# The gate's two fills in the bank of the attention outputs, and beats of tails and slot work moved by one or two

### Which function is being tuned?

```python
h = mamba_tok(x)                       # embedding, 2 layers of: h + mamba(rmsnorm(h))
h = h + mamba(layernorm(h))            # the third selective scan
h = h + experts(layernorm(h))          # 3 attention experts with a gate
h = h + attention(layernorm(h))        # 12 heads of 16
h = h + mlp(layernorm(h))              # 192 -> 768 -> 192

# in a mamba layer: 384 channels, 16 states
h_t = exp(delta_t * A) * h_{t-1} + delta_t * B_t * u_t ;  y_t = sum_n(h_t * C_t) + u_t * D

# the gate of the experts
gate = softmax(relu(x @ Wg1 + bg1) @ Wg2 + bg2)     # 192 -> 32 -> 3
top_w, top_i = top_k(gate, 2); top_w = softmax(top_w)
ys[e] = masked_softmax(q_e @ k_e.T) @ v_e           # each weighted by w_e, then @ Wp + bp
```

### Which lines change?

The first gate fill (matmul to 32 rows) and the second (logits, 12 columns) are written to `outputs` in place of the side banks, with out_full and out_free counted two further per tail. The beats of the last SEED, NEXT_ROWS, STORE, the middle TOP, both TOP_EXP, EV and its copies, QC, AV_OVER, the first YT, the fourth Q, the second HPROJ, the first HID and the second FFN move by one or two.

```diff
--- before.py
+++ after.py
@@ -29,7 +29,7 @@
 
 Y = (2, 3, 4)
 
-SEED = (2, 3, 4)
+SEED = (2, 3, 5)
 OUT = (5, 6)
 RES = (6, 8)
 STAT = (8, 9)
@@ -39,9 +39,9 @@
 
 GATES, GATES_COPY = (24, 28, 32), (25, 29, 33)
 SILU = 22
-NEXT_ROWS = 19
+NEXT_ROWS = 21
 XPROJ, XCOPY = 23, 24
-STORE = 25
+STORE = 27
 DT, DT_COPY = (26, 27, 29), (27, 28, 30)
 
 SOFT = (30, 33, 39)
@@ -51,18 +51,18 @@
 TAIL0 = 11
 T_STAT, T_VAR, T_ROOT, T_STEP, T_X, T_TURN, T_TURNED = (0, 1), 2, 3, 4, 5, (5, 6), (6, 7)
 EX, HE, ML = 0, 41, 107
-GATE, GATE_COPY, GATE2, TOP, TOP_EXP = 8, 9, 10, (11, 13, 17), (12, 16)
+GATE, GATE_COPY, GATE2, TOP, TOP_EXP = 8, 9, 10, (11, 14, 17), (13, 15)
 QK, QK_COPY = (12, 13, 14, 15), (13, 14, 15, 16)
-EV, EV_COPY, QC = (10, 12), (12, 13), 16
+EV, EV_COPY, QC = (9, 10), (10, 12), 17
 UNIT, H_UNIT = 3, 3
-SCORE, LEAST, EXPS, PT, PT_COPY, AV, AV_OVER = 18, 19, 20, 24, 25, 26, 28
-YT, YT_COPY, PROJ, PROJ_ADD = (35, 36), (36, 38), (39, 40), (40, 41)
-Q, Q_COPY = (7, 8, 9, 10, 12, 14), (8, 9, 10, 12, 13, 15)
+SCORE, LEAST, EXPS, PT, PT_COPY, AV, AV_OVER = 18, 19, 20, 24, 25, 26, 27
+YT, YT_COPY, PROJ, PROJ_ADD = (34, 36), (36, 38), (39, 40), (40, 41)
+Q, Q_COPY = (7, 8, 9, 11, 12, 14), (8, 9, 10, 12, 13, 15)
 V, V_COPY = (14, 15), (15, 16)
 H_SCORE, H_LEAST, H_EXPS, H_PT, H_PT_COPY, H_AV, H_AV_OVER = 16, 17, 18, 21, 22, 23, 25
-HYT, HYT_COPY, HPROJ, HPROJ_ADD = (60, 61), (61, 62), (63, 64), (65, 66)
-HID, HID_COPY, GELU = (9, 10, 12, 13, 14, 16), (10, 11, 13, 14, 15, 17), 18
-FFN, FFN_ADD, OUTPUT = (19, 20), (23, 24), 25
+HYT, HYT_COPY, HPROJ, HPROJ_ADD = (60, 61), (61, 62), (63, 65), (65, 66)
+HID, HID_COPY, GELU = (8, 10, 12, 13, 14, 16), (10, 11, 13, 14, 15, 17), 18
+FFN, FFN_ADD, OUTPUT = (19, 21), (23, 24), 25
 
 
 def upto(i, per, k):
@@ -118,7 +118,7 @@
     TAIL_UNITS = E + H
 
     TOGETHER = H // 2
-    OUTPUTS = E + H // TOGETHER
+    OUTPUTS = 2 + E + H // TOGETHER
 
     places = {"first": {}, "loop": {}, "last": {}}
     fills = {"first": 0, "loop": 0, "last": 0}
@@ -490,7 +490,7 @@
                     ins.then_inc(filled, 1)
                 a = units(beat, at_av, count)
                 if a is not None:
-                    x, at_once = (a, 1) if count == E else (E + a // TOGETHER, TOGETHER)
+                    x, at_once = (2 + a, 1) if count == E else (2 + E + a // TOGETHER, TOGETHER)
                     if not numbering:
                         values = [name + ("v" if count == E else "v1", p) for p in range(2)] if a == 0 else []
                         for x_, value in last_in_banks(part, i, [name + ("pT", t0 + a)] + values):
@@ -509,14 +509,20 @@
             def experts(name, beat, t):
                 norm_turned(name, 0, beat, t)
                 if beat == GATE:
-                    from_xT(name + ("gate", 0), t_xT, lambda k: gate1_w[:, k, :], 32, turned(name, 0))
+                    if not numbering:
+                        for x, value in last_in_banks(part, i, turned(name, 0)):
+                            pe.wait_ge(free[x], value)
+                    pe.wait_ge(out_free, upto(i, 2 * OUTPUTS, t * OUTPUTS + 1))
+                    for k in range(CH):
+                        ins = pe.matmul(outputs[0:32, :], gate1_w[:, k, :], t_xT[0:KC, k, :], start=k == 0, stop=k == CH - 1)
+                    ins.then_inc(out_full, 1)
                 if beat == GATE2:
-                    tile, filled = fill(name + ("gate", 1), [name + ("gate", 0)])
+                    pe.wait_ge(out_free, upto(i, 2 * OUTPUTS, t * OUTPUTS + 2))
                     for b in range(SEQS):
-                        to = tile[:, b * E:(b + 1) * E]
+                        to = outputs[:, b * E:(b + 1) * E]
                         pe.matmul(to, g1[:, b * T:(b + 1) * T], gate2_w[:, :], start=True, stop=False)
                         ins = pe.matmul(to, ones[:, :], gate2_b[:, :], start=False, stop=True)
-                    ins.then_inc(filled, 1)
+                    ins.then_inc(out_full, 1)
                 if beat in QK:
                     m = QK.index(beat)
                     first, parts_ = ((0, P), (C, P), (P, HD), (C + P, HD))[m]
@@ -538,7 +544,7 @@
 
                 attend(name, beat, t, E, SCORE, PT, AV, scores, HD + 1, 0)
                 if beat in YT:
-                    pe.wait_ge(out_free, upto(i, 2 * OUTPUTS, t * OUTPUTS + E + 1))
+                    pe.wait_ge(out_free, upto(i, 2 * OUTPUTS, t * OUTPUTS + 2 + E + 1))
                     turn(name + ("yT", YT.index(beat)), mixed)
                 if beat in PROJ:
                     p = PROJ.index(beat)
@@ -990,7 +996,8 @@
             def experts(name, beat, t):
                 norm_turned(name, 0, beat, t)
                 if beat == GATE_COPY:
-                    copy(name + ("gate", 0), g1, 32, ACT.Relu, bias=gate1_b[:, 0:1])
+                    act.wait_ge(out_full, upto(i, 2 * OUTPUTS, t * OUTPUTS + 1))
+                    act.activation(g1, outputs[0:32, :], ACT.Relu, bias=gate1_b[:, 0:1]).then_inc(out_free, 1)
                 if beat in TOP_EXP:
                     x = TOP_EXP.index(beat)
                     act.wait_ge(top_in, upto(i, 2 * 2, t * 2 + x + 1))
@@ -1192,7 +1199,7 @@
                     if weights_ is not None:
                         sums = outputs[:, 0:SEQS * (width + 1)].rearrange("p (b c) -> p b c", b=SEQS)
                         over = rden[:, a, :]
-                        dve.wait_ge(out_full, upto(i, 2 * OUTPUTS, t * OUTPUTS + a + 1))
+                        dve.wait_ge(out_full, upto(i, 2 * OUTPUTS, t * OUTPUTS + 2 + a + 1))
                         link(dve.reciprocal(over, sums[:, :, width]))
                         over = coef[:, a, :]
                         if a == 0:
@@ -1204,7 +1211,7 @@
                         half = a // TOGETHER
                         sums = outputs[:, 0:TOGETHER * SEQS * (width + 1)].rearrange("p (a b c) -> p a b c", a=TOGETHER, b=SEQS)
                         to = mixed[:, :, half * TOGETHER * width:(half + 1) * TOGETHER * width].rearrange("p b (a c) -> p a b c", c=width)
-                        dve.wait_ge(out_full, upto(i, 2 * OUTPUTS, t * OUTPUTS + E + half + 1))
+                        dve.wait_ge(out_full, upto(i, 2 * OUTPUTS, t * OUTPUTS + 2 + E + half + 1))
                         link(dve.reciprocal(rdens[:, :, :], sums[:, :, :, width]))
                         dve.tensor_tensor(to, sums[:, :, :, 0:width], rdens[:, :, :].unsqueeze(3).broadcast_to([P, TOGETHER, SEQS, width]),
                                           ALU.mult).then_inc(out_free, 1)
@@ -1225,11 +1232,11 @@
                     return x.unsqueeze(2).broadcast_to([P, SEQS, E])
 
                 if beat == TOP[0]:
-                    tile, freed = take(name + ("gate", 1))
-                    logits = tile[:, 0:SEQS * E].rearrange("p (b e) -> p b e", e=E)
+                    dve.wait_ge(out_full, upto(i, 2 * OUTPUTS, t * OUTPUTS + 2))
+                    logits = outputs[:, 0:SEQS * E].rearrange("p (b e) -> p b e", e=E)
                     link(dve.tensor_reduce(most, logits, AX.X, ALU.max))
-                    dve.tensor_tensor(shifted, logits, spread(most), ALU.subtract).then_inc(freed, 1)
-                    emptied(name + ("gate", 1))
+                    dve.tensor_tensor(shifted, logits, spread(most), ALU.subtract).then_inc(out_free, 1)
+                    dve.wait_ge(out_free, upto(i, 2 * OUTPUTS, t * OUTPUTS + 3))
                     dve.sem_inc(top_in, 1)
                 if beat == TOP[1]:
                     dve.wait_ge(top_out, upto(i, 2 * 2, t * 2 + 1))
```

### Where does the old version spend its time?

How to read it: one execution, slowest core, us unless ns; L and a number is a source line. 1 busy time by engine, 2 the same in 40 slices (tenths; PEclk the granted TensorE clock), 3 DMA queues, 4 the chain that set the end, 5 groups by cost and what they waited for, 6 DMA issues and landing times. The chain is left out here.

```text
span 12174.9 us, 153265 instructions
## 1 busy us (share of the span) xinstructions
PE 10120.2 (83%) x33042; PEld 5283.5 (43%) x33042; DVE 9171.8 (75%) x12055; ACT 7224.2 (59%) x12941; POOL 9878.7 (81%) x9216
## 2 busy tenths in 40 slices
PE   5788888888888888888888888888888888888887
PEld 2244444443444444444444444434444444444446
DVE  6777877777777777777878777777777777778771
ACT  4556565655666566666565666656665666665653
POOL 6988888878888888887888888788888888878870
PEclk8899999999999999999999999999999999999996
DMA  3222222222222222222222222222222222222220
GB/s 80 80 73 70 75 71 71 72 69 74 70 73 72 70 71 73 72 74 66 75 70 73 73 70 73 68 74 71 72 72 70 72 73 72 74 66 75 69 68 3
DMA packets 493046, 855.55 MB, mean 70 GB/s; under 512 B 71002, under 2 KB 92224, under 8 KB 492000
## 3 DMA queue, kind: packets, MB, share of 16 engines
q1 hardware_dynamic: 485472, 830.98, 23.0%
q0 software_dynamic: 6528, 13.38, 0.7%
HBM read 825.20 MB, written 18.94 MB: 69 GB/s over the span
## 5 line engine op out<-in xcount | busy, mean ns | idle before, releaser
L726 POOL TENSOR_TENSOR state<-w,bw 128x512 f32<-128x512 f32 x4611 | 5796.8, 1271 | 142.9 <-PE y_sum L434 107.9
L434 PE MATMUL y_sum<-state,ident 128*128 128x512 f32 x9216 | 5000.2, 650 | 427.5 <-POOL state L734 278.5
L734 POOL TENSOR_TENSOR state<-state,cw 128x512 f32<-128x512 f32 x3072 | 3907.7, 1272 | 1340.0 <-DVE state L1096 1338.6
L869 ACT ACTIVATE dA<-delta,decay 128x512 f32<-128x512 f32 x4610 | 3171.5, 690 | 2722.7 <-DVE state L1096 1591.5
L1096 DVE TENSOR_TENSOR_SCAN state<-dA,state 128x512 f32<-128x512 f32 x3072 | 3658.5, 1211 | 587.7 <-ACT dA L869 557.8
L434 PEld LDWEIGHTS y_sum<-state,ident 128*128 128x128 f32 x9216 | 1682.3, 205 | 1933.3 <-issue 1155.2
L1096 DVE TENSOR_TENSOR_SCAN dA<-dA,state 128x512 f32<-128x512 f32 x1536 | 1866.1, 1215 | 238.0 <-ACT dA L869 204.1
L409 PE MATMUL side<-xT,in_w 96*128 96x512 f32 x2328 | 1216.3, 648 | 224.3 <-DVE u L1161 138.2
L1106 DVE TENSOR_TENSOR state<-dA,cw 128x512 f32<-128x512 f32 x1536 | 1063.0, 692 | 160.7 <-DVE dA L1096 0.5
L1188 DVE TENSOR_REDUCE least<-side 128x4 f32<-128x512 f32 x480 | 329.8, 687 | 842.5 <-PE side L562 787.7
L1161 DVE SCALAR_TENSOR_TENSOR u<-side,conv_w,u 128x508 f32<-128x508 f32 (+2 forms) x873 | 647.5, 742 | 376.5 <-ACT u L933 355.9
(11 more groups left out here) (160 smaller groups left out, 10908.6 us busy)
## 6 DMA issues: line engine op xcount, KB each, us to landing
bw<-bc_dram SPq DMA_DIRECT2D x1539, 256.0 KB, 3.2
cw<-bc_dram SPq DMA_DIRECT2D x1537, 256.0 KB, 3.2
out_dram<-ht SPq DMA_DIRECT2D x32, 384.0 KB, 2.8
bc_dram<-x_dbl SPq DMA_DIRECT2D x97, 64.0 KB, 1.6
fetched<-in_emb_dram,rows_now POOLq DMA_INDIRECT x136, 3.5
in_w<-in_in_w_dram SPq DMA_DIRECT2D x1, 1152.0 KB
in_w<-in_in_w_dram SPq DMA_DIRECT2D x1, 576.0 KB
out_w<-in_out_w_dram SPq DMA_DIRECT2D x1, 576.0 KB
```

The lines of the kernel that those rows point to most:

```text
L434: pe.matmul(y_sum[m][:, :], ident[:, :], state[n % HRS][:, m, :], start=False, stop=n == NS - 1, skip_group_check=True).then_inc(summed, 1)
L726: pool.tensor_tensor(state[n % HRS][:, m, :], w[s][:, m, :], bw[row % ROWS][:, :], ALU.mult).then_inc(in_ready, 1)
L734: pool.tensor_tensor(state[n % HRS][:, m, :], state[n % HRS][:, m, :], cw[row % ROWS][:, :], ALU.mult).then_inc(weighed, 1)
L869: act.activation(decays_bank(k, ("scan", x))[:, :], delta[s][:, m, :], ACT.Exp, scale=decay[:, l, m, n:n + 1]).then_inc(exp_ready, 1)
```

### How long did it take before?

| what | value |
|---|---|
| time, median of 3 | 12189.17 us (12187.38 to 12189.84) |
| profiled execution, time | 12176.7 us |
| its span | 12174.9 us |
| mean granted clock of TensorE | 0.917 |
| PE busy | 10120.2 us (83%) |
| POOL busy | 9878.7 us (81%) |
| DVE busy | 9171.8 us (75%) |
| ACT busy | 7224.2 us (59%) |
| PEld busy | 5283.5 us (43%) |

### Did it help?

About level: a run takes 0.49% more time than it did.

The changed kernel took 12244.4 us (median, 12241.73 to 12257.78) beside 12187.62 us for the kernel before (12186.35 to 12189.84). The ratio is 1.0049, 95% interval 1.0036 to 1.0062: slower by 57 us, where 44 us less was forecast. The profiled execution took 12257.78 us, 13 us over the median; its span is 12256.0 us at a mean granted clock of 0.910 (0.917 before). The profiled execution of the kernel before took 12176.7 us, 11 us under its median, so the two profiles lie 81 us apart and not 57.

A forecast was written before the change was run, and what follows sets the result against it. A pipeline with no engine full, where POOL and DVE wait for each other and stalls are partly absorbed. 47 us of waits plus perhaps 40 from freed banks, about half counting, give 44 us: 12189 to about 12145, range 12060 to 12215.

The forecast's parts named there:

- what is added: no work: Per tail: no work added, two fewer fills in the side banks, and a later gate result release that nobody waits for.
- The gate's turns in the side banks are removed, so a wait of 12 us goes: Second gate fill's weight load, in half of the tails: its wait for a VectorE reader, 12.1 us in all, goes.
- VectorE's wait for the logits shrinks by 20 us, as the first values fill moves ahead of the gate: VectorE's wait for the gate matmuls, 49.2 us with 15.5 at the end: 20 of the other 34 us go.
- The wait for the exponential halves: First gate exponential and its reader, one beat further from the Silu passes: 15 of VectorE's 30 us wait go.
- The strongest way to the other side: Two-bank order puts score tiles behind slower readers: 0.1 us on each of 480 units, about 12235; slower by over 0.2%: 0.15.
- Banks freed earlier are worth some 40 us, of which half counts: First values copy before the Silu passes frees a bank some 4 us earlier: perhaps 40 us, about half reaching the end.

### Why was the prediction wrong?

The kernel became 57 us slower, 12244 us, where 44 us less was forecast; the time lies above the whole range (12060 to 12215). The step that failed is "what is added: no work": the moved beats were priced at nothing, and two changes of order among them cost more than everything else gained. The gate's new bank is not among the causes: alone, with every beat as before, it took 12188.0 us. The first cause is the MLP's second output fill, moved from beat 20 to 21 of its part of the tail: with it put back alone the changed kernel took 12206 us in place of 12244, and moved alone in the kernel before it took 12245 in place of 12187. The second is the group around the gate (values fills, gate steps, and QC, the convolution that the experts put on q): with it put back as well the kernel took 12140 us. The rest of the change, so left, is 49 us faster than the kernel before; taken off in this order, the two cost 38 and 66 us on top of it.

*The gate's turns in the side banks are removed, so a wait of 12 us goes.* The step failed. With the gate's move alone the kernel took 12188.0 us, ratio 1.0001. The row of 12.1 us for VectorE had gone, and a row of 12.1 us for issue, 16 times too, stood in its place. The forecast took a wait named in the profile for the only thing that held the load back.

*VectorE's wait for the logits shrinks by 20 us, as the first values fill moves ahead of the gate.* It grew from 49.2 to 92.5 us. The change issues the first values fill between the gate's two fills and not ahead of both; with the values fills back in their beats the wait was 49.2 us again. The forecast counted the move's gain, a bank freed some 4 us sooner, and not that the eight matmuls now stand ahead of the logits on the same engine. The gain was in part passed on, too. In the changed kernel the first values copy comes at once, but the second fill now ends while ScalarE is at its two Silu passes, and it is this one's copy that stands behind them, some 2 us (matmuls to 694.10 us, copy at 696.11):

```profile
687.40 1.49 PE L419 MATMUL side<-ev_w,t_xT 97*128 97x195 f32 x8
...
688.93 0.49 ACT L980 ACTIVATE vv<-side 128x390 f32<-128x390 f32 x1 [1.13 <-PE side L419]
...
691.55 2.55 PE L419 MATMUL side<-ev_w,t_xT 97*128 97x195 f32 x8
...
696.11 0.47 ACT L980 ACTIVATE vv<-side 128x390 f32<-128x390 f32 x1
```

*The wait for the exponential halves.* It was 30.2 us and became 60.4, and 33.5 with the MLP's fill put back. The exponential and its reader moved together by one beat, which keeps their distance; more than that the forecast had no row for. Why the MLP's fill bears on it stays open.

*What is added: no work.* True, by the instruction counts, and it is the step that cost the most. The forecast priced the moves around the gate alone and never placed the MLP's fill and QC among the other instructions of their beat. The MLP's fill falls in slot 4 in the same beat as the last gate projection, which is issued first; with two banks in strict turn it thereby takes the bank that the first residual add has yet to read. TensorE waited 52.2 us for that add (15 times 3.5 us), VectorE's wait for the MLP's matmuls went from 119.1 to 196.2 us, and slot 4 lost 3.0 us in every round, 45 us in 15. Issued in the same late beat but ahead of the projection, slot 4 took 117.3 us (117.5 before, 120.4 changed): the order did it. The total then was 12221 us, 14 us over the kernel with the fill put back, a difference outside slot 4 that stays open, as does why the fill cost 38 us in one kernel and 59 in the other. The Trainium skill, in Perfetto Trace Analysis, Optimization Strategy, says that the same gap repeating over a stretch can mean that there is not enough PSUM for the next tile. The trace has such a gap, 3.5 us once a round in front of a bank that was not free; no run tried a third bank, and a swap of two fills was enough to remove it.

QC left a gap of VectorE for a place on the path: late alone, it took the 12140 us kernel to 12254 us. Slot 2 took 126.0 us with QC late and 122.6 or 122.7 with it early, whether or not the gate's steps were moved. How the 66 us split between QC and the moves of values and gate has no single answer, as they depend on each other: QC costs 113 us with the others in their old beats and 24 us with them moved. A part of this is seen: late and with the gate's second exponential in its old beat, VectorE waited 66.8 us for that exponential, and 3.5 us with the gate and values moved, the exponential one beat earlier among them.

*The strongest way to the other side was a shifted bank order that puts score tiles behind slower readers, to 12235 us.* The kind of cause was right, a fill behind a slower reader, but the place was not: the scores' wait was 787.7 and is 789.4 us. The shift from the two missing fills cost nothing when made alone (12188.0 us); the swap came from a moved beat. That the time is only 9 us off is luck.

*Banks freed earlier are worth some 40 us, of which half counts.* The changed kernel without its two bad orders is 49 us faster, but no run assigns this: it is neither the gate's bank (12188.0 us) nor, by the runs, the earlier reading of the attention output (12206 us with it, 12216 without, intervals overlapping, in a kernel that still had QC late). By the profiles it lies in slot 1 (2.6 us a round less) and slot 2 (3.4 us less), and slot 5 takes 2.2 us more. What is left are the seed, the next rows, the store, one q projection and single fills of the heads and the MLP, which were not run apart.

The lower granted clock (0.917 to 0.910) does not explain the loss: with the MLP's fill put back it was 0.919 and the kernel still 20 us slower than before, and with QC alone late it was 0.916, about that of the kernel before, at 12254 us. Whether the clock has a small part in the other 38 us was not separated, but slot 4's 3.0 us arise at one beat, within a wait.

### What carries over to other kernels?

Where tables of beats set the order, look for each moved entry at what else stands in its new beat on the same engine, and in every slot that it falls in; with banks in strict turn, a swap of two fills changes whose reader each of them waits for. A named wait is worth what it holds back only if nothing else would hold the same instruction: try the removal alone before counting it. A kernel of repeated stretches is best compared stretch by stretch and beat by beat, which led here to one beat of slot 4; look at the sums as well as the medians. And a change of a dozen order constants is a sum of gains and losses of the same size that do not add, so take it apart before keeping or dropping it whole: here 57 us slower hid a version 49 us faster.

### What did the runs show of the hardware that was not expected?

The experts' convolution of q is three operations on VectorE, the first on 64x512 elements and the other two on 64x508. In the changed kernel they took 0.54, 0.74 and 0.74 us in all 32 tails, and none of them ran beside a product on POOL. In the 12140 us kernel, where they come a beat earlier, they took 1.28, 1.64 and 1.64 us in 15 tails (those of slot 2), beside products on POOL of which one took 1.45 us where such products take 1.27. In the 16 tails of slot 5 the first operation took 5.1 us, for as long as POOL worked without a pause, and the other two, with POOL standing, 0.74 us:

```profile
6597.86 1.26 POOL L732 TENSOR_TENSOR state<-w,bw 128x512 f32<-128x512 f32 x1
...
6597.96 5.11 DVE L1273 TENSOR_SCALAR qk<-qk,ec_w,ec_b 64x512 f32<-64x512 f32 x1
...
6599.09 1.25 POOL L740 TENSOR_TENSOR state<-state,cw 128x512 f32<-128x512 f32 x1
...
6600.31 2.48 POOL L732 TENSOR_TENSOR state<-w,bw 128x512 f32<-128x512 f32 x2
...
6603.10 0.74 DVE L1274 SCALAR_TENSOR_TENSOR qk<-qk,ec_w 64x508 f32<-64x508 f32 x1
...
6603.88 0.74 DVE L1276 SCALAR_TENSOR_TENSOR qk<-qk,ec_w 64x508 f32<-64x508 f32 x1
```

Here the four products on POOL took their usual time, and VectorE's operation ended 0.3 us behind the last of them. That work on POOL holds such operations back is an inference from these rows; no run isolates it. Still the slow forms in the gaps were the cheaper ones: with QC a beat later, and quick, the kernel took 113 us more.
